# Dealing a sorted edge list to 128 partitions in blocks of 52 instead of runs of 806, and loading the features of 26 columns at once

## The chip, the core and the metric

The kernel runs on one core of one Trainium2 chip. The metric is the time of one launch on the device in microseconds (us); the median of three runs is compared. The core has engines that run side by side, each with its own instruction stream: TensorE (PE; its weight loads are listed apart as PEld), VectorE (DVE), ScalarE (ACT), GpSimd (POOL) and SyncE (SP, which here only issues transfers), and 16 DMA engines that move data between the memory of the device and the on-chip buffer of 128 partitions.

## The reference, cut to what matters

Four graph layers run over 3125 nodes of 128 features and 103125 edges. The edges come sorted by their destination. The change lies in the work that the first two layers share: every edge has a source, a destination, a type and 64 features, and the first layer turns its features into 128 numbers.

```python
src = src[_o]            # edges sorted by dst
dst = dst[_o]
# layer 0, per edge, then summed by node
msg_input = jnp.concatenate([node_feats[dst], edge_feats], axis=1)
h = leaky_relu(msg_input @ msg_w1 + msg_b1)
messages = h @ msg_w2 + msg_b2
aggregated = jax.ops.segment_sum(messages, src, num_segments=n)
# layer 1, per edge
e = leaky_relu(s_src[src] + s_dst[dst])
coef = rel_table[etype, 0] * alpha
out = jax.ops.segment_sum(coef[:, None] * z[src], dst, num_segments=n)
```

## The kernel before, in words

The nodes lie in 25 tiles of 128, so an edge belongs to one of 625 bins (source tile, destination tile). The kernel sorts the edges into these bins in the memory of the device (`sorted_rows`, rows of 132 numbers, 528 bytes), and all later stages read them from there, tile by tile. Bins are padded to whole tiles, and the padding must hold cleared rows.

- **Preamble** (the first `with ExitStack() as ctx`). SP loads the destination, source and type of all edges into `raw` (128 partitions by 806 columns, `EC`), and then clears `sorted_rows` with 188 transfers of 528 KB (`zrow`), 131 of them here and 57 in the next block. Meanwhile DVE, PE and ACT count how many edges of each bin stand in which 13 columns (`hist`, `runs`), normalise the nodes and build tables. ACT issues the loads of nodes and weights on its own queue.
- **Scatter** (the second `with ExitStack() as ctx`, the loops over 31 bodies of `K` = 26 columns, each of two halves of `CH` = 13). The features of a body are loaded into `ef`, two buffers `b`, two halves `h`; PE turns them two columns at a time (`s_pet`, counted in `s_te`, `PAIRS` = 13 for a body), ACT copies them (`eT`), PE multiplies them with the weight (`s_peq`), ACT copies the product into `rows`. DVE works out where each edge goes in its bin (`rank`, `look`, `posf`, `posi`). POOL then issues one indirect transfer for each column: 128 rows, one of each partition, go to the 128 places in `posi` (806 such transfers). POOL's first one waits until all of `sorted_rows` is cleared (`s_zd`). `rows` and `posi` have one buffer for each half, so ACT (`indices`) and DVE (`positions`) wait on `s_sc[h]` until the transfers of the same half of the body before have landed.
- **After that**, one stage goes over the tiles of `sorted_rows` for the first layer and writes matrices of counts and weights, and the later layers read those. These stages hold no line that the change edits.

In the kernel before, partition p holds the edges 806 p to 806 p + 805, and the last partition is 43 edges short. SP's loads of `ef` are ordered by hand: the half h of body i is loaded when PE has turned the same half of body i - 2 (`s_te`), by three transfers: 112 partitions (`PW`), 15 partitions, and the last one. PE waits for them on `s_row[b][h]` before the pairs 0 and `MEET` of a body. The first two bodies are loaded by ACT.

Of the kernel before, what the change touches and what calls it, by code (L numbers as in the profile page):

```python
# [20 lines left out]
ds = bass.ds  # L21

P = 128
# [5 lines left out]
ED = 64  # L29
E = 103125  # L30
EC = -(-E // P)
ER = E - (P - 1) * EC
NREL = 100
BINS = NT * NT
ROW = D + 4
CH = 13
NCH = EC // CH
assert EC % (2 * CH) == 0
G = 4
RING = 8  # L40
BUFS = 4
# [37 lines left out]
def build(nc, x, src, dst, ea, et, w1, b1, w2, b2, u1, c1, u2, c2,  # L79
# [6 lines left out]
    with ExitStack() as top:  # L86
# [102 lines left out]
        with ExitStack() as srt:  # L189
# [22 lines left out]
            with ExitStack() as ctx:  # L212
                SUB = 5 * CH
                NS = -(-EC // SUB)
                PW = P - 16
                CLEARED = TT // ZR * 7 // 10

                def fb(name, shape, dt=F32):
# [57 lines left out]
                @block.sync  # L276
                def _(sp):
                    sp.wait_ge(s_pd, 4)
                    for k, a in enumerate((dst, src, et)):
                        av = a[0:(P - 1) * EC].rearrange("(p c) -> p c", c=EC)  # L280
                        sp.dma_start(raw[0:PW, k, :], av[0:PW, :]).then_inc(s_ix, 16)
                        sp.dma_start(raw[PW:P - 1, k, :], av[PW:P - 1, :]).then_inc(s_ix, 16)
                        sp.dma_start(raw[P - 1:P, k, 0:ER], a[(P - 1) * EC:E].rearrange("(p c) -> p c", p=1)).then_inc(s_ix, 16)
                    sp.wait_ge(s_z, 2)
                    with sp.Fori(0, CLEARED) as n:
                        sp.dma_start(zv[ds(n, 1)].squeeze(0), zrow[:].rearrange("p k w -> p (k w)")).then_inc(s_zd, 16)
# [77 lines left out]
                def _(dve):  # L364
# [13 lines left out]

                    nc.vector.memset(X[:, NT - 1, :], 0.0).then_inc(s_pd, 1)
                    nc.vector.memset(w1bb[:], 0.0).then_inc(s_pd, 1)  # L380
                    nc.vector.memset(raw[:, 2, ER:EC], 0).then_inc(s_pd, 1)
                    nc.vector.memset(raw[:, 0:2, ER:EC], NP - 1).then_inc(s_pd, 1)
                    nc.vector.memset(eps[:], EPS)
                    link(nc.vector.memset(ones[:], 1.0))

# [182 lines left out]
            with ExitStack() as ctx:  # L568
# [8 lines left out]
                MEET = CH // 2  # L577
                NEED = ((2, 4, MEET + 1), (MEET + 3, MEET + 5, PAIRS))
                BODIES = NCH // 2
                PW = P - 16  # L580
                PARTS = ((0,), (1,), (2, 3))
                ef = sb2("ef", [P, 2, 2, CH, ED])
                eT = sb2("eT", [2 * ED, 2, P])
                rows = sb2("rows", [P, 2, CH, ROW])
                binc = sb2("binc", [P, 2, CH])
# [16 lines left out]
                br = pb2("s_binrows", [P, 2, 4, P])  # L602
                tq = pb2("s_turned", [P, 2 * 4, P], F16)
                lk = pb2("s_looked", [P, BANK])
                s_row = [[sem("s_row%d_%d" % (b, h)) for h in range(2)] for b in range(2)]
                s_tl = sem("s_tables_in")
                s_idx = sem("s_row_indices")
                s_hv = sem("s_half_onehots")
# [17 lines left out]
                s_dgo = sem("s_dve_passed")  # L626
                block = ctx.enter_context(nc.Block())

                efv = [ef[:, b, :, :, :].rearrange("p h c d -> p (h c d)") for b in range(2)]
                rowv = rows[:].rearrange("p h c w -> p (h c) w")  # L630

                def prev(i, q):
# [2 lines left out]
                def after(i, h):  # L635
                    return (i, 1) if h == 0 else (i + 1, 0)

                def load(eng, i, b, h):
                    c0 = (i * 2 + h) * CH
                    eav = ea[0:(P - 1) * EC, :].rearrange("(p c) d -> p c d", c=EC)  # L640
                    eng.dma_start(ef[0:PW, b, h, :, :], eav[0:PW, ds(c0, CH), :]).then_inc(s_row[b][h], 16)
                    eng.dma_start(ef[PW:P - 1, b, h, :, :], eav[PW:P - 1, ds(c0, CH), :]).then_inc(s_row[b][h], 16)

                def load_last(eng, i, b, h, n):
                    c0 = (P - 1) * EC + (i * 2 + h) * CH
                    eng.dma_start(ef[P - 1:P, b, h, 0:n, :], ea[ds(c0, n), :].unsqueeze(0)).then_inc(s_row[b][h], 16)

                @block.sync
                def _(sp):
                    with sp.Fori(CLEARED, TT // ZR) as n:  # L650
                        sp.dma_start(zv[ds(n, 1)].squeeze(0), zrow[:].rearrange("p k w -> p (k w)")).then_inc(s_zd, 16)
                    whole = ER // CH // 2
                    even = whole // 2 * 2
                    with sp.Fori(1, even // 2) as m:
                        for b in range(2):
                            for h in range(2):
                                sp.wait_ge(s_te, (m * 2 + b - 2) * PAIRS + (MEET + 1, PAIRS)[h])
                                load(sp, m * 2 + b, b, h)
                                load_last(sp, m * 2 + b, b, h, CH)
                    for i in range(even, BODIES):  # L660
                        for h in range(2):
                            sp.wait_ge(s_te, (i - 2) * PAIRS + (MEET + 1, PAIRS)[h])
                            load(sp, i, i % 2, h)
                            n = min(CH, ER - (i * 2 + h) * CH)
                            if n > 0:
                                load_last(sp, i, i % 2, h, n)
                            else:
                                load_last(sp, 0, i % 2, h, 1)

                @block.scalar  # L670
                def _(act):
                    act.wait_ge(s_pad, 1)
                    for b in range(2):
                        for h in range(2):
                            load(act, b, b, h)
                            load_last(act, b, b, h, CH)
                    act.dma_start(keep[:], tilef[0:TT].partition_broadcast(P)).then_inc(s_tl, 16)
                    for k in range(3):
                        act.dma_start(tilei[:, k, :], tiler[k:k + 1, 0:TT]).then_inc(s_tl, 16)
                    act.wait_ge(s_pad, 2)  # L680

                    def turned(i, h, first):
                        n = i * 2 + h
                        if not first:
                            act.wait_ge(s_lk, n - 1)
                        act.wait_ge(s_tt, n + 1)
                        nc.scalar.activation(ohT[:, h, 0:3, :], tq[:, 0:3, :], ACT.Copy)
                        nc.scalar.activation(ohT[0:QP, h, 3, :], tq[0:QP, 3, :], ACT.Copy).then_inc(s_ot, 1)

                    def projected(i, q):  # L690
                        act.wait_ge(s_q, i * PAIRS + q + 1)
                        nc.scalar.activation(rowv[:, 2 * q:2 * q + 2, 0:D], pe_q[:, q % 2, 0:2 * D].rearrange("p (c d) -> p c d", d=D),
                                             ACT.Copy).then_inc(s_cq, 1)

                    def indices(i, h, first):
                        if not first:
                            act.wait_ge(s_sc[h], i * (16 * CH))
                        act.wait_ge(s_rel, i * 2 + h + 1)
                        act.sem_inc(s_ago, 1)

                        nc.scalar.activation(rows[:, h, :, D:D + 2].rearrange("p c k -> p k c"),  # L701
                                             lo[:, :, ds((i * 2 + h) * CH, CH)], ACT.Copy)
                        nc.scalar.activation(rows[:, h, :, D + 2:D + 3].squeeze(2), relc[:, h, :], ACT.Copy).then_inc(s_idx, 1)

                    def step(i, first, final):
                        for q in range(PAIRS):
                            act.wait_ge(s_te, i * PAIRS + q + 1)
                            nc.scalar.activation(eT[:, q % 2, :], pe_t[:, q % 2, 0:P], ACT.Copy).then_inc(s_ce, 1)  # L708
                            if not (first and q == 0):
                                projected(*prev(i, q))  # L710
                            if q == 0:
                                indices(i, 0, first)
                            if q == MEET:
                                indices(i, 1, first)
                            if q == 2:
                                turned(i, 1, first)
                            if q == MEET + 2 and not final:
                                turned(i + 1, 0, False)
                    turned(0, 0, True)
                    step(0, True, False)  # L720
                    with act.Fori(1, BODIES - 1) as i:
                        step(i, False, False)
                    step(BODIES - 1, False, True)
                    projected(BODIES - 1, PAIRS - 1)
                    act.wait_ge(s_tl, 64)
# [76 lines left out]
                def _(pe):  # L802
# [39 lines left out]

                    def step(i, m, b, first, final):
                        for q in range(PAIRS):
                            if q in (0, MEET):
                                pe.wait_ge(s_row[b][q // MEET], m * 48 + 48)
                                if not (first and q == 0):
                                    project(*prev(i, q), first)
                            nc.tensor.matmul(pe_t[:, q % 2, 0:P], efv[b][:, 2 * q * ED:2 * (q + 1) * ED], ident[:], is_transpose=True,
                                             start=True, stop=True).then_inc(s_te, 1)  # L850
                            if q not in (0, MEET):
# [1217 lines left out]
```

## Time and profile before

| what | us |
|---|---|
| median of 3 runs (3719.78 to 3729.31) | 3722.97 |
| profiled execution, its own time | 3726.31 |
| its span, first to last instruction | 3724.6 |
| POOL's first indirect transfer begins | 280.39 |
| POOL's last indirect transfer begins | 1301.88 |
| first instruction of POOL on the sorted rows | 1314.23 |

The span is divided by when POOL scatters: before 280 it waits, until 1303 it scatters, and after 1314 the stages run that read what was scattered. Times of single instructions are from the profiled execution, whose span is 1.7 us under its own time.

### The profile page before, as it was taken

The numbers are of one execution on the slowest core, as the hardware profiler recorded it, in microseconds if no ns is written. First come the engines' busy times: TensorE is split into PE (matmuls) and PEld (weight loads), VectorE is DVE, ScalarE is ACT, GpSimd is POOL, SyncE is SP. The second block draws the span as 40 slices with busy tenths as digits, with TensorE's granted clock in tenths as the row PEclk, the third lists the DMA queues.
The fourth block names the chain that finished last, engine by engine and source line by source line (L and its number), as shares of the span: only waits on it lengthen the run. The fifth ranks groups of instructions, "written<-read, shape, count | busy, mean of one in ns | idle before, by whom it ended". The sixth has DMA issues, their size and how long they took to land. (4 is left out here: it accounts for less than half of the span.)

```text
span 3724.6 us, 88026 instructions
## 1 busy us (share of the span) xinstructions
PE 2669.1 (72%) x19674; PEld 1962.7 (53%) x19675; DVE 2562.2 (69%) x7923; ACT 1605.3 (43%) x4084; POOL 2003.5 (54%) x2354
## 2 busy tenths in 40 slices
PE   2324555555555388888888888888889777779399
PEld 1213333343343278888888888888862222244245
DVE  8735666666666388888888888888867499920601
ACT  2012222222222267777777777777756223210201
POOL 0007777777777788888888888888840000000100
PEclk9966676776776689999999999999989899979597
DMA  9992222222222167777777777777756488746082
GB/s 383 415 374 72 81 80 77 80 81 76 80 81 76 58 177 212 209 210 210 209 211 207 210 208 210 209 210 208 212 188 249 157 292 298 272 185 256 37 336 85
DMA packets 702423, 696.70 MB, mean 187 GB/s; under 512 B 51182, under 2 KB 633536, under 8 KB 692640
## 3 DMA queue, kind: packets, MB, share of 16 engines
q1 hardware_dynamic: 672386, 636.28, 54.4%
q0 software_dynamic: 25792, 54.52, 4.3%
q10 hardware_dynamic: 4190, 5.22, 0.4%
q8 instruction: 28, 0.46, 0.1%
q14 instruction: 27, 0.22, 0.0%
HBM read 340.91 MB, written 354.90 MB: 187 GB/s over the span
## 5 line engine op out<-in xcount | busy, mean ns | idle before, releaser
L893 POOL DMA_INDIRECT sorted_rows<-rows,posi x806 | 777.0, 964 | 338.8 <-issue 312.9
L1173 DVE SCALAR_TENSOR_TENSOR acc<-acc,keep,pm 128x256 f32<-128x256 f32 x1504 | 716.5, 476 | 158.8 <-DMA count_matrices<-acc 115.5
L1004 POOL TENSOR_SCALAR ohs_e<-iota,rt 128x128 f32<-128x128 f32 x1128 | 668.9, 607 | 11.4 <-DMA rt<-sorted_rows 11.4
L841 PE MATMUL s_peq<-sb_w1bb,eT 128*128 128x256 f32 x806 | 354.2, 533 | 435.4 <-ACT eT L708 416.4
L1100 PE MATMUL pm<-ohw_e,ohs_e 128*128 128x128 f32 x3008 | 662.4, 302 | 0.0
L1013 POOL TENSOR_TENSOR hid<-pre_e,excess 128x512 f32<-128x512 f32 x376 | 520.4, 1384 | 238.9 <-ACT excess L1040 238.9
L1106 PE MATMUL px<-PN,dT 128*128 x4512 | 498.2, 219 | 0.2 <-ACT dT L1047 0.2
L1056 ACT ACTIVATE ohw_e<-ohd_e,rt 128x128 f32<-128x128 bf16 x1504 | 474.6, 386 | 0.0
L1100 PEld LDWEIGHTS pm<-ohw_e,ohs_e 128*128 128x128 f32 x3008 | 459.2, 193 | 0.0
L1099 PE MATMUL pm<-ohd_e,ohs_e 128*128 128x128 bf16 x1504 | 334.0, 222 | 154.0 <-DVE acc L1173 138.4
L841 PEld LDWEIGHTS s_peq<-sb_w1bb,eT 128*128 128x128 f32 x806 | 173.8, 266 | 475.2 <-ACT eT L708 466.9
L1117 PE MATMUL ps<-hid,ohs_e 128*128 128x129 f32 x3008 | 417.8, 281 | 0.5 <-POOL hid L1013 0.5
L1985 POOL TENSOR_TENSOR Z<-Z,Q 128x640 f32<-128x640 f32 x5 | 9.1, 1825 | 721.8 <-DVE Q L1963 721.8
L1040 ACT ACTIVATE excess<-pre_e 128x512 f32<-128x512 f32 x376 | 237.0, 630 | 365.7 <-DVE pre_e L1161 365.7
L1106 PEld LDWEIGHTS px<-PN,dT 128*128 128x128 bf16 x4512 | 382.3, 99 | 18.5 <-issue 0.5
L1117 PEld LDWEIGHTS ps<-hid,ohs_e 128*128 128x128 f32 x3008 | 365.5, 191 | 0.7 <-POOL hid L1013 0.6
L766 DVE SCALAR_TENSOR_TENSOR junkR<-s_binrows,binc,later 128x128 f32<-128x128 f32 x806 | 236.0, 347 | 87.1 <-PE s_binrows L818 87.0
L1857 PE MATMUL num<-ab,hw 128*128 128x512 f32 (+1 forms) x700 | 272.3, 552 | 18.7 <-DMA ab<-count_matrices 18.7
L1099 PEld LDWEIGHTS pm<-ohd_e,ohs_e 128*128 128x128 bf16 x1504 | 146.2, 97 | 224.5 <-DVE acc L1173 205.7
L1161 DVE TENSOR_TENSOR pre_e<-px,rt 128x512 f32<-128x512 f32 x376 | 257.2, 684 | 3.3 <-PE px L1106 1.9
L701 ACT ACTIVATE rows<-lo 128x26 f32 (+1 forms) x62 | 15.4, 249 | 565.3 <-DMA sorted_rows<-rows,posi 565.3
L1153 DVE TENSOR_TENSOR ohd_e<-iota,rt 128x512 bf16<-128x512 bf16 x376 | 256.9, 683 | 0.2 <-DVEq L1145 0.2
(299 smaller groups left out, 4439.5 us busy)
## 6 DMA issues: line engine op xcount, KB each, us to landing
count_matrices<-acc SPq DMA_DIRECT2D x1504, 128.0 KB, 2.2
ab<-count_matrices SPq DMA_DIRECT2D x75, 1600.0 KB, 8.5
sorted_rows<-zrow SPq DMA_DIRECT2D x188, 528.0 KB, 10.3
rt<-sorted_rows SPq DMA_DIRECT2D x376, 264.0 KB, 3.1
arb<-count_matrices SPq DMA_DIRECT2D x25, 1664.0 KB, 6.7
arb<-count_matrices SPq DMA_DIRECT2D x25, 1536.0 KB, 6.5
ef<-in_edge_attr_dram SPq DMA_DIRECT2D x58, 364.0 KB
sorted_rows<-rows,posi POOLq DMA_INDIRECT x806
```

Source lines behind the costliest of these rows:

```text
L841: nc.tensor.matmul(pe_q[:, q % 2, 0:2 * D], eT[:, q % 2, :], w1bb[:], start=True, stop=True).then_inc(s_q, 1)
L893: pool.indirect_dma_start(sortd, bass.IndirectOffsetOnAxis(ap=posi[:, h, c:c + 1], axis=0), rows[:, h, c, :], None).then_inc(s_sc[h], 16)
L1004: last = nc.gpsimd.tensor_scalar(ohs[:, k % BUFS, j, :], iota128[:], rt[:, k, j, D + 1:D + 2], None, ALU.is_equal)
L1013: nc.gpsimd.tensor_tensor(hid[:, k % 2, :, 0:D], pre[:, k % 2, :, :], excess[:, k % 2, :, :], ALU.add).then_inc(s_g, 1)
L1056: last = nc.scalar.activation(ohw[:, k % BUFS, j, :], ohd[:, k % BUFS, j, :], ACT.Copy, scale=rt[:, k, j, D + 2:D + 3])
L1099: nc.tensor.matmul(pm[:, q, j % 2, 0:P], ohs16[:, kp % BUFS, j, :], ohd[:, kp % BUFS, j, :], start=True, stop=True)
L1100: last = nc.tensor.matmul(pm[:, q, j % 2, P:2 * P], ohs[:, kp % BUFS, j, :], ohw[:, kp % BUFS, j, :], start=True, stop=True)
L1106: last = nc.tensor.matmul(px[:, kh % 2, j, :], dT[:, kh % 2, j, :], PN[:, ds(dt[j], 1), part, :].squeeze(1), start=(part == 0), stop=(part ...
L1117: last = nc.tensor.matmul(ps[:, k % 2, 0:D + 1], ohs[:, k % BUFS, j, :], hid[:, k % 2, j, :], start=(j == 0), stop=(j == G - 1))
L1161: nc.vector.tensor_tensor(pre[:, k % 2, :, :], px[:, k % 2, :, :], rt[:, k, :, 0:D], ALU.add).then_inc(s_pre, 1)
L1173: nc.vector.scalar_tensor_tensor(acc[:, k % SUMS, j, :], before, keep[:, at:at + 1] if isinstance(at, int) else keep[:, ds(at, 1)], pm[:, ...
L1857: last = nc.tensor.matmul(num[:, c, 0:b - a], hw[:, r, :], ab[:, r, :, :].rearrange("p q d -> p (q d)")[:, a:b], start=first and r == 0, s ...
```

## The change

Edges are dealt in blocks: block m holds 128 x 52 edges, of which partition p holds 52 in a row. There are 15 such blocks (`NBLK`, 99840 edges, columns 0 to 779); the 3285 edges left go to the last 26 columns, 26 to each of 126 partitions and 9 to the next. Two bodies are one block, so the features of one body are 26 x 256 bytes in each of 128 partitions, out of one region of 128 x 52 edges. One transfer loads them, when PE has turned all of body i - 2, and PE waits for a body once. The three index arrays are loaded by pieces of 52 numbers.

```diff
-ER = E - (P - 1) * EC
+BC = 4 * CH
+NBLK = EC // BC
+TC = EC - NBLK * BC
+TP, TR = divmod(E - NBLK * P * BC, TC)
...
-                        av = a[0:(P - 1) * EC].rearrange("(p c) -> p c", c=EC)
-                        sp.dma_start(raw[0:PW, k, :], av[0:PW, :]).then_inc(s_ix, 16)
-                        sp.dma_start(raw[PW:P - 1, k, :], av[PW:P - 1, :]).then_inc(s_ix, 16)
-                        sp.dma_start(raw[P - 1:P, k, 0:ER], a[(P - 1) * EC:E].rearrange("(p c) -> p c", p=1)).then_inc(s_ix, 16)
+                        at = NBLK * P * BC
+                        sp.dma_start(raw[:, k, 0:NBLK * BC].rearrange("p (m c) -> p m c", c=BC),
+                                     a[0:at].rearrange("(m p c) -> p m c", p=P, c=BC)).then_inc(s_ix, 16)
+                        sp.dma_start(raw[0:TP, k, NBLK * BC:EC], a[at:at + TP * TC].rearrange("(p c) -> p c", c=TC)).then_inc(s_ix, 16)
+                        sp.dma_start(raw[TP:TP + 1, k, NBLK * BC:NBLK * BC + TR],
+                                     a[at + TP * TC:E].rearrange("(p c) -> p c", p=1)).then_inc(s_ix, 16)
...
-                s_row = [[sem("s_row%d_%d" % (b, h)) for h in range(2)] for b in range(2)]
+                s_row = [sem("s_row%d" % b) for b in range(2)]
...
-                def load(eng, i, b, h):
-                    c0 = (i * 2 + h) * CH
-                    eav = ea[0:(P - 1) * EC, :].rearrange("(p c) d -> p c d", c=EC)
-                    eng.dma_start(ef[0:PW, b, h, :, :], eav[0:PW, ds(c0, CH), :]).then_inc(s_row[b][h], 16)
-                    eng.dma_start(ef[PW:P - 1, b, h, :, :], eav[PW:P - 1, ds(c0, CH), :]).then_inc(s_row[b][h], 16)
+                def load(eng, m, b):
+                    eav = ea[0:NBLK * P * BC, :].rearrange("(m p c) d -> m p c d", p=P, c=BC)
+                    eng.dma_start(ef[:, b, :, :], eav[ds(m, 1), :, b * K:(b + 1) * K, :].squeeze(0)).then_inc(s_row[b], 16)
...
-                            for h in range(2):
-                                sp.wait_ge(s_te, (m * 2 + b - 2) * PAIRS + (MEET + 1, PAIRS)[h])
-                                load(sp, m * 2 + b, b, h)
-                                load_last(sp, m * 2 + b, b, h, CH)
+                            sp.wait_ge(s_te, (m * 2 + b - 1) * PAIRS)
+                            load(sp, m, b)
...
-                            if q in (0, MEET):
-                                pe.wait_ge(s_row[b][q // MEET], m * 48 + 48)
-                                if not (first and q == 0):
-                                    project(*prev(i, q), first)
+                            if q == 0:
+                                pe.wait_ge(s_row[b], m * 16 + (32 if final else 16))
+                            if q in (0, MEET) and not (first and q == 0):
+                                project(*prev(i, q), first)
```

On SP, at the start of the program, the index arrays are loaded ahead of the clearing; partitions x pieces x numbers stand at the end of a row.

```order
-L281 DMA raw<-in_dst_dram 112x806
-L282 DMA raw<-in_dst_dram 15x806
-L283 DMA raw<-in_dst_dram 1x763
-L281 DMA raw<-in_src_dram 112x806
-L282 DMA raw<-in_src_dram 15x806
-L283 DMA raw<-in_src_dram 1x763
...
+L284 DMA raw<-in_dst_dram 128x15x52
+L286 DMA raw<-in_dst_dram 126x26
+L287 DMA raw<-in_dst_dram 1x9
+L284 DMA raw<-in_src_dram 128x15x52
+L286 DMA raw<-in_src_dram 126x26
+L287 DMA raw<-in_src_dram 1x9
```

Three transfers for each array stay three, in the same place; the big one now has 15 pieces of 52 numbers (208 bytes) for each partition where it had one piece of 806 (3224 bytes).

On SP, in the loop of the scatter, this is what one pass of the loop held of body 2m (an ISA row at L641 or L644 waits or works out an address), and what one pass holds now of bodies 2m and 2m + 1.

```order
-L641 ISA
-L641 DMA ef<-in_edge_attr_dram 112x832
-L642 ISA
-L642 DMA ef<-in_edge_attr_dram 15x832
-L646 ISA
-L646 DMA ef<-in_edge_attr_dram 1x832
...
+L644 ISA
+L644 DMA ef<-in_edge_attr_dram 128x1664
+L652 REGISTER_ALU
+L644 ISA
+L644 DMA ef<-in_edge_attr_dram 128x1664
```

The three rows of one half stood four times in a pass, twelve transfers in all; two are left. On PE, DVE, ACT and POOL the instructions of the scatter stand in the same order as before.

## Rows read from the trace of the kernel before

**Rows 1.** Windows of the whole span: busy time, calls, clock, DMA share, GB/s.
```profile
core 0: us, PE busy (x) PEld busy (x) DVE busy (x) ACT busy (x) POOL busy (x), PEclk, DMA share, GB/s
14.00:265.00 251.00, 80.84 (x1080) 56.32 (x1080) 174.81 (x511) 29.31 (x90) 5.82 (x2) 0.91 1.03 413
272.00:279.00 7.00, 0.00 (x0) 0.00 (x0) 0.00 (x0) 0.00 (x0) 0.00 (x0) 0.50 0.07 26
281.00:1303.00 1022.00, 531.50 (x2632) 378.57 (x2632) 623.54 (x3801) 269.27 (x1017) 776.39 (x806) 0.70 0.25 77
1315.00:3725.00 2410.00, 2056.78 (x15962) 1527.82 (x15962) 1760.05 (x3602) 1306.73 (x2976) 1210.75 (x1522) 0.94 0.69 211
```

**Rows 2.** Indirect transfers by tile: ns min/median/max, first and last start.
```profile
L893 POOL DMA_INDIRECT sorted_rows<-rows,posi x806: 954/958/1199, 280.4 to 1301.9; - x162
```

**Rows 3.** Timeline of POOL around 710 us: start, us, engine, line, idle before.
```profile
708.37 0.95 POOL L893 DMA_INDIRECT sorted_rows<-rows,posi  x1 [0.30 <-issue]
709.63 0.96 POOL L893 DMA_INDIRECT sorted_rows<-rows,posi  x1 [0.30 <-issue]
...
726.04 0.96 POOL L893 DMA_INDIRECT sorted_rows<-rows,posi  x1 [0.30 <-issue]
```

**Rows 4.** Transfers from 272 to 279 us: queue, packets, MB, share of 16.
```profile
q1 hardware_dynamic: 53, 0.18, 6.6%
```

**Rows 5.** Transfers from 0 to 270 us: the queues that fetch instructions.
```profile
q8 instruction: 8, 0.13, 0.2%
q14 instruction: 5, 0.04, 0.0%
```

**Rows 6.** Instructions on the tile `posi` around 210 us: ns, first and last start.
```profile
L759 DVE CAST posi<-posf x1: 168/168/168, 210.6 to 210.6; 128x13 int32<-128x13 f32 x1
```

**Rows 7.** Transfers from 2 to 12 us (q1 holds SP's index loads).
```profile
DMA packets 1094, 2.52 MB, mean 252 GB/s; under 512 B 68, under 2 KB 68, under 8 KB 1094
q1 hardware_dynamic: 426, 1.15, 45.6%
```

**Rows 8.** Transfers from 14 to 30 us (q1 clears, q10 loads weights, 512 bytes each).
```profile
DMA packets 3045, 6.54 MB, mean 409 GB/s; under 512 B 362, under 2 KB 1651, under 8 KB 3045
q1 hardware_dynamic: 1566, 5.88, 89.9%
q10 hardware_dynamic: 1479, 0.67, 14.4%
```

**Rows 9.** Transfers from 105 to 110 us (q10 writes 100-byte rows of `row_inc`).
```profile
q10 hardware_dynamic: 27, 0.00, 0.4%
```

**Rows 10.** Timeline of DVE, the first use of the indices.
```profile
14.03 1.00 DVE L387 TENSOR_SCALAR hi<-raw 128x1612 int32<-128x1612 int32 x1 [12.39 <-DMA raw<-in_edge_type_dram]
```

**Rows 11.** Transfers from 300 to 1250 us (q0 scatters, q1 loads features).
```profile
q0 software_dynamic: 23952, 50.60, 15.8%
q1 hardware_dynamic: 8960, 23.85, 9.5%
```

**Rows 12.** Timeline of SP: the first of three transfers, for three halves in a row.
```profile
701.71 0.32 SPq L641 DMA_DIRECT2D ef<-in_edge_attr_dram  x1
718.03 0.32 SPq L641 DMA_DIRECT2D ef<-in_edge_attr_dram  x1
735.29 0.32 SPq L641 DMA_DIRECT2D ef<-in_edge_attr_dram  x1
```

**Rows 13.** Waits of all engines from 300 to 1250 us: total, times, longest.
```profile
ACT rows L701 <- DMA sorted_rows<-rows,posi: 467.6, 57, 9.2
PEld s_peq L841 <- ACT eT L708: 369.6, 129, 7.0
...
DVE posi L759 <- DMA sorted_rows<-rows,posi: 141.8, 57, 3.8
```

**Rows 14.** Windows of the indirect transfers alone, with and without feature loads.
```profile
300.00:500.00 200.00, 151.88 (x158) 0.70 0.26 79
1250.00:1300.00 50.00, 38.03 (x40) 0.62 0.16 54
```

**Rows 15.** Timeline of ACT around 710 us.
```profile
710.85 0.25 ACT L701 ACTIVATE rows<-lo 128x26 f32 x1 [8.76 <-DMA sorted_rows<-rows,posi]
...
719.31 0.38 ACT L692 ACTIVATE rows<-s_peq 128x256 f32<-128x256 f32 x1
```

More of the change, by code:

```diff
@@ L38 @@
 assert EC % (2 * CH) == 0
+BC = 4 * CH
+NBLK = EC // BC
+TC = EC - NBLK * BC
+assert TC == 2 * CH
+TP, TR = divmod(E - NBLK * P * BC, TC)
 G = 4
@@ L214, in build @@
                 NS = -(-EC // SUB)
-                PW = P - 16
                 CLEARED = TT // ZR * 7 // 10
@@ L380, in _ @@
                     nc.vector.memset(w1bb[:], 0.0).then_inc(s_pd, 1)
-                    nc.vector.memset(raw[:, 2, ER:EC], 0).then_inc(s_pd, 1)
-                    nc.vector.memset(raw[:, 0:2, ER:EC], NP - 1).then_inc(s_pd, 1)
+                    nc.vector.memset(raw[:, 2, NBLK * BC:EC], 0).then_inc(s_pd, 1)
+                    nc.vector.memset(raw[:, 0:2, NBLK * BC:EC], NP - 1).then_inc(s_pd, 1)
                     nc.vector.memset(eps[:], EPS)
@@ L579, in build @@
                 BODIES = NCH // 2
-                PW = P - 16
                 PARTS = ((0,), (1,), (2, 3))
-                ef = sb2("ef", [P, 2, 2, CH, ED])
+                ef = sb2("ef", [P, 2, K, ED])
                 eT = sb2("eT", [2 * ED, 2, P])
@@ L627, in build @@
                 block = ctx.enter_context(nc.Block())
-                efv = [ef[:, b, :, :, :].rearrange("p h c d -> p (h c d)") for b in range(2)]
+                efv = [ef[:, b, :, :].rearrange("p c d -> p (c d)") for b in range(2)]
                 rowv = rows[:].rearrange("p h c w -> p (h c) w")
@@ L636, in after @@
                     return (i, 1) if h == 0 else (i + 1, 0)
-                def load(eng, i, b, h):
-                    c0 = (i * 2 + h) * CH
-                    eav = ea[0:(P - 1) * EC, :].rearrange("(p c) d -> p c d", c=EC)
-                    eng.dma_start(ef[0:PW, b, h, :, :], eav[0:PW, ds(c0, CH), :]).then_inc(s_row[b][h], 16)
-                    eng.dma_start(ef[PW:P - 1, b, h, :, :], eav[PW:P - 1, ds(c0, CH), :]).then_inc(s_row[b][h], 16)
-                def load_last(eng, i, b, h, n):
-                    c0 = (P - 1) * EC + (i * 2 + h) * CH
-                    eng.dma_start(ef[P - 1:P, b, h, 0:n, :], ea[ds(c0, n), :].unsqueeze(0)).then_inc(s_row[b][h], 16)
+                def load(eng, m, b):
+                    eav = ea[0:NBLK * P * BC, :].rearrange("(m p c) d -> m p c d", p=P, c=BC)
+                    eng.dma_start(ef[:, b, :, :], eav[ds(m, 1), :, b * K:(b + 1) * K, :].squeeze(0)).then_inc(s_row[b], 16)
                 @block.sync
@@ L651, in _ @@
                         sp.dma_start(zv[ds(n, 1)].squeeze(0), zrow[:].rearrange("p k w -> p (k w)")).then_inc(s_zd, 16)
-                    whole = ER // CH // 2
-                    even = whole // 2 * 2
-                    with sp.Fori(1, even // 2) as m:
+                    with sp.Fori(1, NBLK) as m:
                         for b in range(2):
-                            for h in range(2):
-                                sp.wait_ge(s_te, (m * 2 + b - 2) * PAIRS + (MEET + 1, PAIRS)[h])
-                                load(sp, m * 2 + b, b, h)
-                                load_last(sp, m * 2 + b, b, h, CH)
[L660 to L668, printed above, removed]
+                            sp.wait_ge(s_te, (m * 2 + b - 1) * PAIRS)
+                            load(sp, m, b)
+                    sp.wait_ge(s_te, (BODIES - 2) * PAIRS)
+                    at = NBLK * P * BC
+                    sp.dma_start(ef[0:TP, 0, :, :], ea[at:at + TP * TC, :].rearrange("(p c) d -> p c d", c=TC)).then_inc(s_row[0], 16)
+                    sp.dma_start(ef[TP:TP + 1, 0, 0:TR, :], ea[at + TP * TC:E, :].unsqueeze(0)).then_inc(s_row[0], 16)
                 @block.scalar
@@ L673, in _ @@
                     for b in range(2):
-                        for h in range(2):
-                            load(act, b, b, h)
-                            load_last(act, b, b, h, CH)
+                        load(act, 0, b)
                     act.dma_start(keep[:], tilef[0:TT].partition_broadcast(P)).then_inc(s_tl, 16)
```

## The prediction, made before the change was run

> **What bounds the kernel now.** I read the windows of the whole span first, to see which engine has no idle time in which stretch, and then the timeline of that engine. From 281 to 1303 us POOL is busy for 776 of 1022 us with 806 indirect transfers [rows 1]; no other engine comes near. The gaps are no waits for anybody: each transfer takes 958 ns in the median and 954 at least [rows 2], and 0.30 us of "issue" lies before each, so that they start 1.26 us apart [rows 3]. 806 x 1.262 is 1017 of the 1021.5 us from the first start to the last [rows 2]; all irregularities together are under 5 us. The scatter is POOL's issue rate and nothing else.
>
> When it starts is set by the DMA engines. From 14 to 265 us all 16 are full (share 1.03), and from 272 to 279 us a share of 0.07 is left, which is one engine of 16 [rows 1]. Its packets are still SP's: 53 in 7 us, 0.18 MB [rows 4], the end of the clearing. POOL's first transfer waits for that and begins at 280.4 [rows 2]. Why one engine is late can be read from the fetches of instructions: 13 packets of 0.17 MB, 0.2% of 16 engines' 270 us [rows 5], which is some 9 us of one engine, about what it trails by (my inference; the rows don't name the engine). DVE, PE and ACT are not the reason: the first positions are ready at 210.6 [rows 6], 70 us early. So every microsecond that the DMA engines get to do before 280 us moves the end of the kernel by one microsecond, and one saved brings it forward.
>
> After 1315 us nothing is edited: the order of edges inside a bin changes, the number of tiles does not, since it depends on the counts of the bins alone.
>
> **The change part by part.**
>
> *Index loads.* Now q1 is busy for 45.6% of the 10 us from 2 to 12 us, 4.56 us of all 16 engines, for 426 packets [rows 7]; 68 of these are under 512 bytes (completions), so 358 of the 384 pieces of 3.2 KB are in it, some 204 ns each. All 384 are 384 x 204 / 16 = 4.9 us for each engine. After the change there are 3 x 128 x 15 = 5760 pieces of 208 bytes, 360 for each engine, and 3 x 127 short ones, under 0.4 us. No row shows 208 bytes, so the price has two bounds. Above, pieces of 512 bytes: 14.4% of 16 us x 16 engines over 1651 - 362 = 1289 pieces, 28.6 ns if the small completions cost nothing [rows 8]. Below, pieces of 100 bytes: 0.4% of 5 us x 16 over 27 packets, 12 ns [rows 9]. The two give 10.3 and 4.3 us for 360 pieces; with the short ones, 10.7 and 4.7. The difference to 4.9 is +5.8 or -0.2 us. These first reads run slow, though: 73 us of engine time for 1.15 MB [rows 7], 63 ns for a KB, where the same queue later takes 230 us for 5.88 MB [rows 8], 39 ns. If small pieces are slowed by the same 1.62, the upper bound is 46 ns, and the difference +12 us. On the line between the two rows 208 bytes cost 16.4 ns, +1.4 us with the short ones, and with the slowness 26.6 ns, +5 us. I take the middle, **+3 us**, on every DMA engine, the late one too, and so on the start of the scatter. DVE's first use of the indices moves from 14.03 [rows 10] by as much, which the 70 us of slack hide.
>
> The Trainium skill (DMA: Bandwidth & Descriptors, Specifications) speaks against this part: it wants 512 bytes for line rate, and says that below it an engine reads, modifies and writes. If each small piece then cost two of 512 bytes, an estimate by this page is 360 x 57 ns = 20.6 us, and the sum 16 us more than now. The 100-byte pieces at 12 ns do not show it; they write to the device's memory, though, while the index pieces are read from it.
>
> *Feature loads, during the clearing.* ACT's twelve become two. The bytes are the same, and an engine that had 7 + 1 pieces for each half has 8 of double size for the body: 0.
>
> *Feature loads, in the scatter.* Both kinds of traffic take 15.8% and 9.5% of the DMA engines [rows 11], so bandwidth is not short. What changes is lead. A half's load is issued every 16.3 to 17.3 us [rows 12] and used one and a half bodies later. Now all of body i goes out when body i - 2 is turned, and PE needs it one body later, after 33 us. PE's waits in this stretch are for ACT's copies (369.6 us on the projection); none is named for the features [rows 13]. SP issues two transfers for twelve; nothing else is queued behind its wait until the scatter ends, and then only the loads of the next stage, which wait for the scatter anyhow. PE's second wait in a body goes, behind which the transposes and lookups were queued: 0, because PE has slack. Price if the cover were gone: only a load later than 33 us would reach POOL.
>
> *Where the rows land.* Before, the 128 rows of a column had 128 distant destinations; now a column spans 6656 sorted edges, about 200 nodes, so two or three destination tiles and some 60 bins, and rows next to each other are written in the same transfer. This can make the writes faster or slower. POOL's issue doesn't wait for them: its 958 ns and 0.30 us were the same with feature loads beside it as without (151.88 us for 158, 38.03 for 40) [rows 14]. What waits for landings are ACT and DVE, 467.6 and 141.8 us in all, 57 times each [rows 13], and both have slack: a half ends with the transfer of 708.37 [rows 3], ACT goes on at 710.85 and has filled the next rows by 719.69 [rows 15], and POOL comes to them at 726.04 [rows 3]. A landing may come 6 us later before POOL notices. For throughput: 15.8% of 950 us over 749 transfers are 0.20 us for each of the 1.26, so writes must become six times dearer to bound. Bounds 0 and 0; I take 0.
>
> *POOL's long transfers.* 776.39 us over 806 [rows 1] is a mean of 963 ns, 5 over the median; with the gaps that follow, 5 us in all at most. Some may come from the feature loads. Bounds -5 and +2, taken 0.
>
> Sum: 3726.3 for the profiled execution becomes about 3729.3. The median of the runs shown is 3.3 us below that execution, so **3726 us**.
>
> **The rivals.**
>
> *Slower, by the small pieces.* The index load takes so long that the clearing ends over 11 us later. It decides from (11.2 + 4.9) / 360 = 45 ns for a piece, just under the upper bound of 46 ns. For it speaks that nothing of 208 bytes is in the rows and the early reads are slow; against it that 100 bytes cost 12 ns. At the bound the time would be 3723 + 12 = 3735 us. Chance 0.09. The rule of the skill named above would act in this way.
>
> *Slower, by the landings.* Neighbouring rows written at once hinder each other until the DMA engines and no longer POOL set the step of 1.26 us. From six times the 0.20 us on; at seven times the step is 1.4 us, 806 x 0.14 = +113, 3836 us. Against it: the margin. Chance 0.03.
>
> *Faster.* POOL's step gets shorter with fewer, larger transfers beside it or with rows that lie closer. For more than 11 us, 14 ns of 1262 are needed. Against it: 954 ns is the floor in all 806, and most are within 4 ns of it; taking out all long ones gives 5 us, 3718. At 1.24 us it would be 18 us, 3705 us. Chance 0.06.
>
> *No change for the features.* That halving the lead or joining the loads is seen nowhere is my forecast, with 0.82.
>
> **How the numbers follow.** A measurement of this kernel can tell about 0.3%, 11 us, from no change. The likeliest case alone lies between 3723 - 5 and 3723 + 6, and the three runs scatter by -3 and +6 about their median: 3715 to 3735. On the upper side stands the dearer rival with 3735, to which a part of that scatter comes: 3715 to 3738. Faster 0.06, same 0.82, slower 0.12.
>
> **What would show it.** In the profile after: POOL's median at 958 ns, starts 1.26 us apart, 806 of them in about 1021 us; the first at 283 instead of 280.4; DVE's first use of the indices at 17 instead of 14. q1's packets in the first 12 us tell the price of 208 bytes. No wait of PE for `ef`. Wrong would be: a first transfer after 290 (the small pieces), a step over 1.27 us with waits on `rows` (landings), or a median under 950 ns (the faster rival).

## The result: 0.4% slower, with the time inside the range, where no change was forecast

The changed kernel takes 3737.57 us (median of 9 runs, 3732.87 to 3742.93), the kernel before 3723.01 (10 runs, 3714.82 to 3729.31). The ratio is 1.0040, 95% interval 1.0029 to 1.0051: 14.6 us slower. I had forecast 3726 and no change. The profiled execution of the changed kernel has a time of 3733.99 us, 7.7 more than that of before; it lies 3.6 under its median, and that of before lies 3.3 above its own.

The windows of the changed kernel, cut at the same events as before:

```profile
core 0: us, PE busy (x) PEld busy (x) DVE busy (x) ACT busy (x) POOL busy (x), PEclk, DMA share, GB/s
14.00:265.00 251.00, 80.98 (x1080) 56.94 (x1080) 174.75 (x511) 29.01 (x90) 5.82 (x2) 0.92 1.03 410
272.00:279.00 7.00, 0.00 (x0) 0.00 (x0) 0.00 (x0) 0.00 (x0) 0.00 (x0) 0.50 0.17 72
283.00:1306.00 1023.00, 528.41 (x2632) 376.24 (x2632) 623.26 (x3801) 269.01 (x1017) 777.57 (x806) 0.70 0.23 77
1318.00:3732.00 2414.00, 2060.88 (x15962) 1527.89 (x15962) 1760.80 (x3602) 1306.37 (x2976) 1217.68 (x1523) 0.94 0.69 211
```

Against [rows 1] the engines do the same work in the same busy time. From 272 to 279 us more of the clearing is left: a share of 0.17 for 0.07. The last stretch is 2414 us long for 2410, with PE, DVE and ACT within 0.2% of their busy time and POOL 7 us over it.

The indirect transfers by tile, and POOL's first instruction of the stage over the tiles with its last (the line of `hid`, which POOL computes once for a group of four tiles, 376 groups):

```profile
L880 POOL DMA_INDIRECT sorted_rows<-rows,posi x806: 954/958/1314, 282.9 to 1305.6; - x162
L1000 POOL TENSOR_TENSOR hid<-pre_e,excess x376: 1262/1353/1780, 1327.6 to 2744.9; 128x512 f32<-128x512 f32 x188
```

The scatter begins 2.5 us later than in [rows 2], 282.86 for 280.39, and takes 1022.7 us from first to last start for 1021.5. The tile stage takes 2744.9 - 1327.6 = 1417.3 us; before, the same two starts were 1412.7 us apart:

```profile
L1013 POOL TENSOR_TENSOR hid<-pre_e,excess x376: 1265/1330/1768, 1323.8 to 2736.5; 128x512 f32<-128x512 f32 x188
```

POOL's extra busy time is in this line, but doesn't set the stage: among the runs below, `hid` has a median of 1272 ns in a stage of 1420.1 us (run 12) and of 1370 ns in one of 1412.5 us (run 1). So the 7.6 us of this execution's span are +2.5 at the start, +1.2 in the scatter, and +4.6 in a stage that no edit touches; less than a microsecond comes back later.

The transfers of the first microseconds (2 to 12 us), SP's timeline there, and DVE's first use of the indices:

```profile
DMA packets 4724, 2.38 MB, mean 238 GB/s; under 512 B 3919, under 2 KB 3956, under 8 KB 4724
q1 hardware_dynamic: 3903, 0.79, 46.8%
```

```profile
1.46 0.45 SPq L284 DMA_DIRECT2D raw<-in_dst_dram  x1
1.96 1.13 SPq L286 DMA_DIRECT2D raw<-in_dst_dram  x1
...
3.86 5.17 SPq L286 DMA_DIRECT2D raw<-in_src_dram  x1
...
10.71 3.84 SPq L286 DMA_DIRECT2D raw<-in_edge_type_dram  x1
14.59 0.85 SPq L287 DMA_DIRECT2D raw<-in_edge_type_dram  x1
15.73 8.03 SPq L291 DMA_DIRECT2D sorted_rows<-zrow  x8
```

```profile
19.79 1.00 DVE L392 TENSOR_SCALAR hi<-raw 128x1612 int32<-128x1612 int32 x1 [18.21 <-DMA raw<-in_edge_type_dram]
```

q1's 3903 packets took 46.8% of 160 us of engine time, 19.2 ns each, and nearly all are the pieces of 208 bytes. 360 pieces for each engine are 6.9 us, with the short ones some 7.3, for 4.9 before: +2.4, which agrees with the delay of the scatter. The sum is an estimate: from 10 to 16 us the DMA share is 1.24 to 1.30, so the times of packets overlap there.

Waits from 310 to 1250 us of the changed kernel (total, times, longest), beside [rows 13]:

```profile
ACT rows L688 <- DMA sorted_rows<-rows,posi: 472.0, 57, 9.5
PEld s_peq L828 <- ACT eT L695: 372.7, 127, 7.0
...
DVE posi L746 <- DMA sorted_rows<-rows,posi: 146.4, 57, 3.8
```

All three stand within 5 us of before, and nobody waits for `ef`: the scatter itself didn't notice the joined loads or the new order of rows.

### The profile page after: what moved, and what is told of

It is laid out like the page before. It is cut to its first block and busy times, and to the rows that moved or that the text cites. A ratio compares the mean times of both kernels' runs of the same rounds, so it can differ in the third digit from the quotient of the medians.

```text
span 3732.2 us, 87594 instructions
## 1 busy us (share of the span) xinstructions
PE 2670.3 (72%) x19674; PEld 1961.1 (53%) x19675; DVE 2561.9 (69%) x7923; ACT 1604.4 (43%) x4084; POOL 2010.9 (54%) x2354
```

## Theories and experiments

The expectations speak of these theories. **A**: the pieces of 208 bytes alone cost the time. **B**: the new order of the rows inside the bins makes something later slower. **C**: the joined feature loads cost something in themselves. **D**, formed after the first four runs: it is the layout of SP's program. The change removes 38 instructions of SP (48 with the address moves that go with a transfer in a loop) and 10 of ACT ahead of the tile stage, so the loop of that stage stands elsewhere in the program. Each ratio is to the kernel before, timed beside it on the same chip in five rounds, with its 95% interval. In the runs that take one part alone (1, 2, 3 and 9), an edge meets another edge's features or indices; the amount of work is the same.

**1. Small pieces alone.** The kernel before; the index arrays are read in pieces of 208 bytes, in 27 transfers for 9, with their numbers permuted inside a partition.

```diff
-sp.dma_start(raw[0:PW, k, :], av[0:PW, :]).then_inc(s_ix, 16)
-sp.dma_start(raw[PW:P - 1, k, :], av[PW:P - 1, :]).then_inc(s_ix, 16)
+for lo_, hi_ in ((0, PW), (PW, P - 1)):
+    for j in range(3):
+        sp.dma_start(raw[lo_:hi_, k, 0:780].rearrange("p (b a c) -> p a b c", a=3, c=52)[:, j, :, :],
+                     av[lo_:hi_, 0:780].rearrange("p (a b c) -> p a b c", a=3, c=52)[:, j, :, :]).then_inc(s_ix, 16)
+    sp.dma_start(raw[lo_:hi_, k, 780:EC], av[lo_:hi_, 780:EC]).then_inc(s_ix, 16)
...
```

> The kernel before, in which each partition keeps its 806 consecutive edges, but the index arrays are read in pieces of 52 numbers (208 bytes), stored in another order of the pieces, so that they stay small; features are not reordered with them, so an edge meets another edge's features. Theory A (small pieces): clearing ends about 2.5 us later, first indirect transfer about 283 us, the rest unchanged: +2 to +3 us in the time (ratio 1.0007). If small pieces had cost the whole change it would be +14 (1.004). Theory B (order of the rows in the bins) expects no more than the same +2 to +3, because the 128 rows of a column still go to distant bins. Theory C (features, program layout): +2 to +3.

1.0012 (1.0003 to 1.0021). The scatter begins at 286.1 us, 5.7 later than before:

```profile
L896 POOL DMA_INDIRECT sorted_rows<-rows,posi x806: 954/958/1283, 286.1 to 1308.1; - x162
```

Small pieces cost what they delay the scatter by: 5.7 us lie inside the interval, which is 1.1 to 7.8 us. This form delays it over twice as long as the changed kernel's does: its pieces take 21.6 ns each from 2 to 12 us (3198 packets of q1 in 43.2% of 160 us), and from 18 to 22 us the DMA share falls to 0.67 and 0.76, where it is 1.05 in the kernel before. Why these engines run short of work was not tested.

**2. New dealing, old features.** The kernel before with the changed kernel's index loads.

```diff
-sp.dma_start(raw[0:PW, k, :], av[0:PW, :]).then_inc(s_ix, 16)
...
+sp.dma_start(raw[:, k, 0:NBLK * BC].rearrange("p (m c) -> p m c", c=BC),
+             a[0:at].rearrange("(m p c) -> p m c", p=P, c=BC)).then_inc(s_ix, 16)
...
```

> The kernel before with only the index arrays dealt and loaded as in the change; features are loaded as before, so an edge meets another edge's features. Theory A: +2 to +3 us. Theory B (rows of a bin now lie in another order, which slows the stage that reads the tiles, 1315 to 2745 us): nearly all of the change, +10 to +15 us (ratio 1.003 to 1.004), with the stage at least 5 us longer. Theory C: +2 to +3 us.

1.0012 (1.0003 to 1.0021), with the scatter at 283.0. The same as the small pieces alone, although the rows now lie in the new order: B falls as the cause of the whole.

**3. Joined features, old dealing.** The changed kernel with the index loads of before.

```diff
-sp.dma_start(raw[:, k, 0:NBLK * BC].rearrange("p (m c) -> p m c", c=BC),
-             a[0:at].rearrange("(m p c) -> p m c", p=P, c=BC)).then_inc(s_ix, 16)
...
+sp.dma_start(raw[0:PW, k, :], av[0:PW, :]).then_inc(s_ix, 16)
+sp.dma_start(raw[PW:P - 1, k, :], av[PW:P - 1, :]).then_inc(s_ix, 16)
...
```

> The changed kernel with the index arrays dealt and loaded as before; features are loaded in one transfer for each body as in the change, so an edge meets another edge's features. Theory A and theory B: no change, 0 within 3 us (ratio 1.000). Theory C (the joined loads or the shorter program shift something later): +8 to +12 us (ratio 1.003), with the first indirect transfer at 280.

1.0019 (1.0010 to 1.0027), though the scatter begins at 280.02, where it did before, and takes 1023.2 us. The loss lies in the tile stage, 1421.1 us long:

```profile
L1000 POOL TENSOR_TENSOR hid<-pre_e,excess x376: 1264/1318/1743, 1325.2 to 2746.3; 128x512 f32<-128x512 f32 x188
```

A alone falls. C would have to act in a stage that begins after the last feature is used.

**4. The changed kernel again**, without an edit.

> The changed kernel itself, on the same chip and beside the same runs of the kernel before as the three others. All theories: ratio 1.003 to 1.005; its profile says whether the tile stage is longer by some 5 us again (theory B) or by more, or whether that was chance of one execution.

1.0033 (1.0020 to 1.0046), the scatter at 282.8, a tile stage of 1423.7 us. The slowdown repeats, at the lower side of its first interval. The same program's tile stage took 1417.3 us in one execution and 1423.7 in the other, so one trace tells that stage's length to some 6 us only; the time of one pass of its loop, below, is steadier.

**What the tile stage waits for.** In this stage SP reads row numbers, and for each of four tiles of a group adds `acc` to the count matrices by a transfer (`step`, `rows = loads(...)`). Its loop runs through 193 instructions for 8 groups. Over 41 passes of the kernel before, the median times of these instructions, each from its start to the next one's, add up to 30.29 us; taking for each of them a time that only one pass in twenty goes below gives 30.15. So hardly any of a pass can be waiting. The lists of waits say the same (kernel before; total, times, longest): in the whole run three of SP's 1504 additions waited for `acc`, while DVE, which fills `acc`, waits for SP's transfers to free it (from 1400 to 2690 us):

```profile
SPq L974 <- DVE acc L1173: 1.3, 3, 0.7
DVE acc L1173 <- DMA count_matrices<-acc: 113.3, 215, 1.1
```

The records of semaphores give the margin: from 1400 to 2690 us the value that an addition waits for had come at least 8.39 us before it was issued in the kernel before (7.77 in the changed one), 9.1 in the median. So SP does not wait for anybody: it issues one instruction after the other, and **SP's instruction stream sets the pace of the tile stage**. Busy shares don't show it (the highest from 1400 to 2690 us is PE's, 0.89), since instructions that issue transfers are not counted as busy.

In this stream a few places cost some 0.1 us more than the same instruction does elsewhere. Before there is one in the loop, the transfer at position 102, 0.51 us for 0.42. In the changed kernel there are two, at 22 and 150: that is 102 + 48, and 128 before it. Positions 128 apart that move with the number of instructions ahead suggest the fetching of instructions. But the queues that fetch them [rows 5] move nothing while the loop runs: from 1400 to 2690 us every packet is q1's, in the kernel before

```profile
DMA packets 549216, 270.16 MB, mean 209 GB/s; under 512 B 27200, under 2 KB 549216, under 8 KB 549216
q1 hardware_dynamic: 549216, 270.16, 77.3%
```

and in the changed one (547006 of 547006). So no transfer that brings instructions comes with a pass, and what SP does at such a place stays open. The next runs test whether the places make the loss.

**5. The changed kernel with fillers.** 48 instructions on SP and 10 on ACT, which add to a semaphore that nobody reads, after their work in the scatter.

```diff
...
+for _k in range(48):
+    sp.sem_inc(s_fill[0], 1)
...
+for _k in range(10):
+    act.sem_inc(s_fill[1], 1)
```

> The changed kernel with fillers (increments of a semaphore that nobody waits for) behind the feature loads: 48 on SP and 10 on ACT, so that every later instruction of both programs stands where it stood before. Theory D (layout: the shorter programs of SP and ACT move places at which the fetch of instructions costs time, in the loop over the tiles): a pass of that loop (8 groups of 4 tiles) goes back from 30.50 to about 30.35 us, and what is left is the index load, +2 to +4 us, ratio 1.0010. Theory C (the joined loads themselves cost something): no effect of the fillers, ratio 1.003 to 1.004.

1.0008 (0.9999 to 1.0017). The place is back at position 102. With 58 instructions more, the ratio is 1.0008 where the change alone had 1.0040. What is left fits the later start, 282.7; the scatter in this trace is also 5.9 us longer than before, which is taken up below.

**6. The kernel before, shifted.** 208 fillers on SP (48 places back is 80 ahead, and 128 more) and 246 on ACT.

```diff
+for _k in range(208):
+    sp.sem_inc(s_dgo, 1)
...
+for _k in range(246):
+    act.sem_inc(s_ago, 1)
```

> The kernel before with 208 fillers on SP and 246 on ACT in the block of the scatter, off the path there, so that all later instructions stand 256 less 48 and 256 less 10 places further: where the changed kernel has them, if the fetch works in a power of two up to 256. No other work is changed. Theory D: a pass over 8 groups takes 30.50 us instead of 30.35, the time rises by 6 to 8 us, ratio 1.002. Theory C: ratio 1.000.

1.0025 (1.0016 to 1.0034). The places stand at 22 and 150, as in the changed kernel, and a pass takes 30.45 us, for 30.51 there: the loss that run 3 shows (1.0019), without any of the change. The profiled execution was the fastest of the eleven, 12 us under their median, so its trace shows less of the loss than the ratio does.

**7 and 8. SP or ACT.** The changed kernel with SP's 48 fillers alone, and with ACT's 10 alone, lines as in run 5.

> The changed kernel with the 48 fillers on SP alone. Theory D, if SP's fetches are what counts: as with both, ratio 1.0010, 30.35 us for a pass; if ACT's are: ratio 1.003, 30.50 us. Theory C: 1.003 to 1.004.

> The changed kernel with the 10 fillers on ACT alone. Theory D, if ACT's fetches are what counts: ratio 1.0010, 30.35 us for a pass; if SP's are: 1.003, 30.50 us. Theory C: 1.003 to 1.004.

SP's fillers alone give 1.0010 (1.0001 to 1.0019), ACT's 1.0036 (1.0022 to 1.0050). It is SP's program, not ACT's. One pass of SP's loop in the changed kernel (timeline: start, duration of four transfers of `count_matrices` together; the loop's branch lies inside the first row):

```profile
2427.20 3.02 SPq L961 DMA_DIRECT2D count_matrices<-acc  x4
2430.61 0.39 SPq L948 DMA_DIRECT2D rt<-sorted_rows  x1
2431.29 2.84 SPq L961 DMA_DIRECT2D count_matrices<-acc  x4
...
2435.15 2.70 SPq L961 DMA_DIRECT2D count_matrices<-acc  x4
...
2446.32 2.69 SPq L961 DMA_DIRECT2D count_matrices<-acc  x4
...
2450.05 2.87 SPq L961 DMA_DIRECT2D count_matrices<-acc  x4
```

And with SP's 48 fillers:

```profile
2431.71 3.06 SPq L964 DMA_DIRECT2D count_matrices<-acc  x4
...
2435.80 2.70 SPq L964 DMA_DIRECT2D count_matrices<-acc  x4
...
2443.25 2.69 SPq L964 DMA_DIRECT2D count_matrices<-acc  x4
...
2446.97 2.87 SPq L964 DMA_DIRECT2D count_matrices<-acc  x4
```

After the branch's 3.02 and 3.06 us, one kernel has two long groups (2.84 and 2.87 us for 2.70), the other has one. The rows left out, to the next branch, lie at 2.68 to 2.70 us.

**9. Joined features with fillers.** Run 3 with the fillers of run 5.

> The changed kernel with the index arrays dealt and loaded as before (an edge meets another edge's features) and with fillers, 48 on SP and 10 on ACT, so that later instructions stand where they stood before: the joined feature loads alone. Theory D (layout): a pass of the tile loop takes 30.35 us, first indirect transfer at 280 us, ratio 1.000 within 0.001. Theory C (the joined loads cost something themselves): 1.002, as without the fillers.

0.9997 (0.9988 to 1.0006), where run 3 had 1.0019: C falls. Joined loads cost nothing that can be measured once the loop stands where it stood. (The first transfer begins at 281.4 here, 1 us later than before, with the index loads of before; the cause is open.)

```profile
L1005 POOL TENSOR_TENSOR hid<-pre_e,excess x376: 1265/1273/1737, 1326.3 to 2742.2; 128x512 f32<-128x512 f32 x188
```

**10. Blocks of 130 columns.** The change with larger blocks: the indices come in pieces of 520 bytes, and SP's loads are written out, with 32 fillers on SP, so that one place stands in the loop, and 10 on ACT.

```diff
-BC = 4 * CH
+BC = 10 * CH
...
-with sp.Fori(1, NBLK) as m:
-    for b in range(2):
-        sp.wait_ge(s_te, (m * 2 + b - 1) * PAIRS)
-        load(sp, m, b)
+for i in range(2, BODIES - 1):
+    sp.wait_ge(s_te, (i - 1) * PAIRS)
+    load(sp, i, i % 2)
...
+for _k in range(32):
+    sp.sem_inc(s_fill[0], 1)
...
```

> The change with blocks of 130 columns instead of 52 (pieces of 520 bytes in the index loads, 144 for each DMA engine instead of 360; five bodies to a block, feature loads written out one by one) and with fillers that put later instructions where they stood before. Output is that of the reference. Theory A for the index load (a piece costs about 9 ns and then by its size): some 30 ns each, 4.3 us plus the short ones, so the first indirect transfer at 280 to 281 us instead of 283; with theory D a ratio of 1.000 within 0.001, so no price of the change is left. If small pieces are not the price of the late start, it stays at 283 us and the ratio at 1.001.

0.9994 (0.9985 to 1.0003). The scatter begins at 279.8; from 2 to 12 us a piece takes 31.7 ns (2257 packets of q1 in 44.7% of 160 us), where some 30 was expected. Both prices of the change are gone; it is not measurably faster than before.

```profile
L885 POOL DMA_INDIRECT sorted_rows<-rows,posi x806: 954/958/1302, 279.8 to 1303.3; - x162
L1005 POOL TENSOR_TENSOR hid<-pre_e,excess x376: 1265/1275/1759, 1325.1 to 2736.3; 128x512 f32<-128x512 f32 x188
```

**11 and 12. Fillers in the kernel before.** 32 on SP, which leaves one place in the loop (at 70), and 64, which makes two (at 38 and 166).

```diff
+for _k in range(32):
+    sp.sem_inc(s_dgo, 1)
```

> The kernel before with 32 fillers on SP behind its feature loads, nothing else. In the traces so far the places at which SP loses 0.1 us in the loop over the tiles lie 128 instructions apart; the loop has 193, and before one of them falls into it. With 32 more instructions one falls into it again, 32 places earlier. Theory D, if the number of such places counts: 30.35 us for a pass, ratio 1.000. If the place counts too: anything up to 30.5 us and 1.002.

> The kernel before with 64 fillers on SP behind its feature loads, nothing else. Now two such places fall into the loop over the tiles. Theory D, if their number counts: about 30.5 us for a pass and a ratio of 1.002, as in the changed kernel. Theory C: 1.000.

1.0007 (0.9998 to 1.0016) and 1.0013 (1.0004 to 1.0022). The second is slower than no change, the first is not shown to be. Two places measured less here than in run 6, but the two intervals overlap and the passes are alike, 30.46 and 30.45 us. Whether it counts which instruction stands at a place, or whether ACT's 246 fillers do something, these runs don't tell.

All of them in one table. A pass is the median time from one `hid` to the eighth after it; the sum is the shift of the first indirect transfer plus 47 times the shift of a pass, over 3726 us, worked out before rounding, so it draws on the trace of one execution alone. It leaves out the length of the scatter.

| run | ratio measured | first transfer | places | tile stage | pass | ratio by the sum |
|---|---|---|---|---|---|---|
| before | 1 | 280.4 | 1 | 1412.7 | 30.34 | 1 |
| 1 pieces | 1.0012 | 286.1 | 1 | 1412.5 | 30.31 | 1.0011 |
| 2 indices | 1.0012 | 283.0 | 1 | 1415.7 | 30.36 | 1.0009 |
| 5 after, fillers | 1.0008 | 282.7 | 1 | 1415.4 | 30.36 | 1.0008 |
| 7 after, SP fillers | 1.0010 | 283.0 | 1 | 1413.8 | 30.32 | 1.0004 |
| 9 features, fillers | 0.9997 | 281.4 | 1 | 1415.9 | 30.36 | 1.0005 |
| 10 blocks of 130 | 0.9994 | 279.8 | 1 | 1411.2 | 30.28 | 0.9991 |
| 11 before, 32 | 1.0007 | 280.0 | 1 | 1415.3 | 30.36 | 1.0001 |
| 12 before, 64 | 1.0013 | 280.1 | 2 | 1420.1 | 30.46 | 1.0014 |
| 6 before, shifted | 1.0025 | 279.4 | 2 | 1416.1 | 30.45 | 1.0011 |
| 3 features | 1.0019 | 280.0 | 2 | 1421.1 | 30.50 | 1.0019 |
| after | 1.0040 | 282.9 | 2 | 1417.3 | 30.51 | 1.0028 |
| 4 after again | 1.0033 | 282.8 | 2 | 1423.7 | 30.53 | 1.0031 |
| 8 after, ACT fillers | 1.0036 | 282.8 | 2 | 1421.4 | 30.51 | 1.0027 |

Every kernel with one place has a shorter pass than every kernel with two, by 0.09 us or more; the tile stages are in the same order, but by 0.2 us only. The sum falls short of the interval for run 6, by 0.0005, and just short for the first measurement of the change; it lies within it elsewhere. The scatter took 1021.5 to 1024.8 us in most of these traces and 1027.4 to 1028.7 in those of runs 5, 7 and 8. Counted in, it would put runs 5 and 7 at 1.0025 and 1.0023, over their intervals. But the kernel before is slower as well on the chip of runs 5 to 8 (median 3730.13 us, for 3723.01 to 3726.25 in the other measurements) and has no trace there, and run 6's trace, with 1023.8, is of one execution far under its median. So whether the longer scatter belongs to that chip or to the changed kernel is open.

## Why the prediction was right or wrong

**The bound of the scatter: right.** POOL's median is 958 ns, the scatter takes 1022.7 us where I said about 1021, and no wait for the features appears.

**Index loads, +3 us: right.** 208 bytes cost 19.2 ns, between my 16.4 and 26.6, and the first transfer begins at 282.9 where I said 283. The bounds of 46 ns and -0.2 us were not reached. The rule that I had weighed (the Trainium skill, DMA: Bandwidth & Descriptors, Specifications) would have priced a piece at 57 ns, as an estimate; for these reads the trace doesn't agree with that price. DVE's first use came at 19.79 and not at 17: SP's issue of the short transfer behind 1920 pieces took up to 5.17 us, which I had not priced. It cost DVE nothing, since positions had 70 us of slack, and the DMA engines had work nearly all the while: after the first 4 us their share falls under 1 only from 16 to 20 us, to 0.90 and 0.88.

**Feature loads, 0: right by themselves.** Run 9 holds them alone at 0.9997. **Landings, 0: right;** ACT's and DVE's waits for them stand within 5 us of before. **POOL's long transfers:** +1.2 us in the profiled execution, inside -5 to +2. In those of runs 5, 7 and 8 the scatter took 1027.4 to 1028.7 us, with a median of 962 ns for 958, and in that of run 6, on the same chip, 1023.8 with 958; the cause of this is open.

**"After 1315 us nothing is edited", taken as 0: wrong.** This is the step that failed. What is edited is the number of instructions on SP ahead of this stage, and SP's stream is what paces it. A pass of 30.34 us became 30.51, and 47 passes make 8 us by that; the profiled execution shows +4.6 between the same two starts. I had read SP only for whom it makes wait in the scatter, and took for granted that unedited code runs unchanged. With SP's 48 fillers the ratio falls to 1.0010 (run 7), and fillers alone slow the kernel before to 1.0013 and 1.0025 (runs 12 and 6). No rival of mine held this, and the 0.12 for slower came from small pieces and landings. That 3737.57 us lies inside my 3715 to 3738 is luck: the upper end was made by pieces of 46 ns and a scatter 12 us late, and the pieces took 19.2 ns and made it 2.5 us late.

**The size of the whole.** 2.5 and 8 us are 10.5 of the 14.6 measured. The parts measured alone, 1.0008 to 1.0012 (runs 2, 5, 7) and 1.0019 (run 3), give 1.0027 to 1.0031, and the whole gave 1.0033 to 1.0040 (after, and runs 4 and 8). Some 1 to 5 us are in the intervals of these measurements, or not found.

## What to carry to other kernels

An engine that only issues transfers can be the bound of a stage while every busy share is under 0.9: read its own list of waits and its timeline; if it names no wait there while others wait for its transfers, it is the bound. Where that is so, instructions added or removed anywhere ahead on that engine can move the whole time by some tenths of a per cent (1.0013 and 1.0025 by fillers alone, runs 12 and 6), so a difference of that size is put down to an edit only after fillers have put the loop back in its place. Small pieces of a load are priced by what they delay on full DMA engines: with the larger block (130 columns here) the price was gone.

## What was not expected of the hardware

- Places on SP, 128 instructions apart (22 and 150, 38 and 166), cost about 0.1 us each time that the loop comes by (0.51 us for 0.42 at a transfer, 0.16 for 0.08 at register work), and move one place earlier in the loop for each instruction that is put ahead (102, 70 and 38 with 0, 32 and 64 fillers). No transfer of an instruction queue comes with them.
- A transfer with 1920 pieces of 208 bytes holds up SP's issue: the next one takes 1.13 to 5.17 us; with pieces of 520 bytes (768 of them) it took 0.55 to 2.22.
